# A graph layer over a dense adjacency matrix: one more block held in SBUF at each row's end, and the row's last sums moved to TensorE

### Which function is being tuned?

```python
def layer(x, A, W, b, gamma, beta):
    H = jnp.maximum(layernorm(x), 0.0)              # rows of 64
    A = A.at[idx, idx].add(1.0)
    d = jax.lax.rsqrt(A.sum(axis=1))
    out = (d[:, None] * A * d[None, :]) @ (H @ W + b)
    mean, var = out.mean(axis=0), out.var(axis=0)
    out = (out - mean) * jax.lax.rsqrt(var + 1e-5) * gamma + beta
    return x + jax.nn.leaky_relu(out, negative_slope=0.01)
```

### Which lines change?

`HELD` goes from 21 to 22: 68 blocks off the diagonal are kept instead of 66, and 52 are loaded twice instead of 54. At rows 4 to 7, 10 and 11, 22 slots are taken at the row's end instead of 21, and at row 8, 21 instead of 20; three or four of the 25 circulate there. Of the closing block TensorE now adds three quarters (`last_sums`) and VectorE one. From row 3 on, extra matmuls (`keep_clock`) whose results nobody reads run on TensorE: in rows 3 to 11 3, 8 or 14 of them ahead of the last sums, where the plan has TensorE idle for one, two or three loads, and six behind the degree where it is idle there; in all rows from 3 on two between the last sums and the degree. Those on `dps` add into columns 256 to 511 of that bank. The plan's durations are changed to match.

```diff
--- before.py
+++ after.py
@@ -11,7 +11,7 @@
 RB = TS // P
 HALF = TS // 2
 SLOTS = 25
-HELD = 21
+HELD = 22
 LATE_ROW = 13
 BANKS = 7
 RESTART_BANK = {0: 0, 1: 6}
@@ -100,7 +100,7 @@
                 step = new_step("tile", g, c, t)
                 nth += 1
                 step["block"] = nth
-                adds += 1 if nth == 1 else 2
+                adds += 1 if nth in (1, blocks) else 2
                 step["load"]["summed"] = adds
                 if nth == blocks:
                     step["load"]["split"] = g
@@ -123,8 +123,10 @@
     return steps
 
 
-LOAD, TURN, FIRST, ADD, CLOSE, FOLD, PIECE = 2.49, 2.6, 1.25, 2.5, 1.5, 0.75, 2.1
-PRODUCT, COLD, PART, DEGREE, SCALE = 1.97, 3.6, 2.9, 1.5, 2.8
+LOAD, TURN, FIRST, ADD, CLOSE, FOLD, PIECE = 2.49, 2.6, 1.25, 2.5, 0.8, 0.75, 2.1
+PRODUCT, COLD, SCALE = 1.97, 3.6, 2.8
+PART, PART_END, DEGREE = {True: 2.2, False: 3.6}, {True: 1.1, False: 1.9}, {True: 1.1, False: 1.9}
+CLOCK, CLOCK_ROWS = {3: 14, 2: 8, 1: 3}, range(3, 12)
 
 
 def make_plan(steps):
@@ -135,7 +137,7 @@
     for s in (*X_SLOTS, SCRATCH_SLOT):
         free_at[s] = 80.0
     occupant = {}
-    waiting, y_at, begun, parts_done = [], {}, set(), set()
+    waiting, y_at, begun, parts_done, warm = [], {}, set(), set(), {}
     now = dict(pe=0.0, dve=15.0, act=15.0, load=6.0)
 
     def row_of(u):
@@ -163,11 +165,15 @@
                     start, u = max(start, r), d
         waiting.remove(u)
         pe_order.append(u)
+        u["from"] = start
         if u["kind"] == "part":
-            now["pe"] = start + PART
+            idle = start - now["pe"] if u["g"] in CLOCK_ROWS else 0
+            u["ahead"] = max((n for n in CLOCK if idle > LOAD * n), default=0)
+            warm[u["g"]] = u["g"] >= CLOCK_ROWS[0]
+            now["pe"] = max(start + PART[warm[u["g"]]], u["landed"] + PART_END[warm[u["g"]]])
             parts_done.add(u["g"])
         elif u["kind"] == "deg":
-            now["pe"] = start + DEGREE
+            now["pe"] = start + DEGREE[warm[u["g"]]]
             y_at[u["g"]] = now["pe"] + SCALE
             if far_pieces(u["g"]):
                 now["dve"] = max(now["dve"], now["pe"] + 0.3)
@@ -240,7 +246,7 @@
             if step["closes_row"]:
                 g, at = step["g"], now["dve"]
                 half_landed = ld["land"] - LOAD / 2
-                waiting.append(dict(kind="part", g=g, seq=-2, ready=lambda at=half_landed: at))
+                waiting.append(dict(kind="part", g=g, seq=-2, landed=ld["land"], ready=lambda at=half_landed: at))
                 waiting.append(dict(kind="deg", g=g, seq=-1, ready=lambda g=g, at=at: at if g in parts_done else None))
         elif step["kind"] == "again":
             ld["sum_end"] = ld["land"]
@@ -248,6 +254,9 @@
     while waiting:
         assert pe_step(float("inf"))
     assert len(products) == G * G
+    for u, after in zip(pe_order, pe_order[1:]):
+        if u["kind"] == "deg":
+            u["idle"] = u["g"] in CLOCK_ROWS and after["from"] - u["from"] - DEGREE[True] > 2.0
     return products, pe_order, reserved
 
 
@@ -520,12 +529,21 @@
                                               start=opens and k == 0, stop=end and k == RB - 1)
                 mm.then_inc(used, 1)
 
-            def half_sum(g):
+            def keep_clock(n, into, alone):
+
+                for i in range(n):
+                    h = i % 2
+                    nc.tensor.matmul(into[F * h:F * (h + 1), HALF:2 * HALF], y[:, 0, :],
+                                     y[:, 0:RB, :].rearrange("p r f -> p (r f)"), start=alone, stop=alone)
+
+            def last_sums(g):
                 ld = closing_load[g]
                 wait_load(pe, ld)
                 if g >= 1:
                     pe.wait_ge(deg_ready, g)
-                for k in range(RB // 2):
+                for k in range(RB - 1):
+                    if k == 2:
+                        wait_rest(pe, ld)
                     for r in range(RB):
                         nc.tensor.matmul(dps[:, r:r + 1], tile(ld)[:, k, P * r:P * (r + 1)], ones[:, 0:1],
                                          start=k == 0 and r == 0, stop=False)
@@ -587,9 +605,20 @@
                 if kind == "product":
                     product(u)
                 elif kind == "part":
-                    half_sum(u["g"])
+                    free = u["g"] in CLOCK_ROWS
+                    if free:
+                        pe.wait_ge(x_ready, CH)
+                        pe.wait_ge(y_ready, 1)
+                    if free and u["ahead"]:
+                        wait_load(pe, loads[closing_load[u["g"]]["n"] - u["ahead"]])
+                        keep_clock(CLOCK[u["ahead"]], acc[LN_BANKS[1]], True)
+                    last_sums(u["g"])
+                    if u["g"] >= CLOCK_ROWS[0]:
+                        keep_clock(2, dps, False)
                 elif kind == "deg":
                     degree(u["g"])
+                    if u["g"] in CLOCK_ROWS and u["idle"]:
+                        keep_clock(6, acc[LN_BANKS[1]], True)
                 elif kind == "spread":
                     if swaps:
                         pe.wait_ge(other_stat, swaps)
@@ -677,10 +706,8 @@
                         link(nc.vector.tensor_tensor(rs[:], racc[:, 0], racc[:, 1], ALU.add))
                     if step["closes_row"]:
                         wait_rest(dve, ld)
-                        for k in range(2, RB):
-                            dve.wait_ge(summed, sums)
-                            nc.vector.tensor_tensor(rs[:], rs[:], tile(ld)[:, k], ALU.add).then_inc(summed, 1)
-                            sums += 1
+                        nc.vector.tensor_tensor(rs[:], rs[:], tile(ld)[:, RB - 1], ALU.add).then_inc(summed, 1)
+                        sums += 1
                         if pieces := far_pieces(g):
                             dve.wait_ge(far_done, step["fars"])
                             nc.vector.tensor_reduce(farsum[:, g % 2].unsqueeze(2),
```

### Where does the old version spend its time?

How to read it: one execution, slowest core, us unless ns; L and a number is a source line. 1 busy time by engine, 2 the same in 40 slices (tenths; PEclk the granted TensorE clock), 3 DMA queues, 4 the chain that set the end, 5 groups by cost and what they waited for, 6 DMA issues and landing times.

```text
span 815.9 us, 11697 instructions
## 1 busy us (share of the span) xinstructions
PE 604.1 (74%) x4836; PEld 467.6 (57%) x4836; DVE 527.1 (65%) x552; ACT 135.5 (17%) x181; POOL 65.6 (8%) x62
## 2 busy tenths in 40 slices
PE   0344556465656769797778896979898989999893
PEld 0233344253545657585657585858676666788661
DVE  1783874446465869898979889899999950100213
ACT  3704934342322020101010000000000000000102
POOL 0122010000000000100000101010100011111300
PEclk9999566868695959797969696989897989999997
DMA  9999999999999999999999999999999999999994
GB/s 370 422 419 420 421 420 420 422 418 420 403 423 414 420 412 415 412 417 415 419 391 422 371 415 367 414 415 408 420 420 421 418 419 421 420 419 422 420 419 164
DMA packets 50564, 332.31 MB, mean 407 GB/s; under 512 B 5456, under 2 KB 5712, under 8 KB 14416
## 3 DMA queue, kind: packets, MB, share of 16 engines
q1 hardware_dynamic: 50224, 331.37, 98.7%
q10 hardware_dynamic: 288, 0.20, 0.1%
HBM read 329.45 MB, written 2.10 MB: 406 GB/s over the span
## 4 chain that ended last, share of the span: by engine, by line
issue 32%; PE 25%; DVE 24%; DMA 14%; POOL 3%; ACT 1%; DVEq 0%; ACTq 0%; POOLq 0%; SPq 0%
PE acc L518 23%; DVE racc L670 19%; DMA tiles<-adjt_dram 13%; POOL tiles L467 2%; DMA tiles<-consts_dram 1%; PE dps L536 1%; POOL dinv L471 1%; DVE rs L682 1%; PE dps L545 1%; POOL y L475 1%; DVE tiles L710 1%; DVE tiles L701 1%; DVE tiles L703 0%; DVE rs L677 0%; PE acc L563 0%
## 5 line engine op out<-in xcount | busy, mean ns | idle before, releaser
L518 PE MATMUL acc<-tiles,y 128*64 128x256 f32 x4096 | 491.7, 400 | 40.9 <-POOL y L475 20.6
L670 DVE TENSOR_TENSOR racc<-racc,tiles 128x1024 f32<-128x1024 f32 x340 | 418.0, 1229 | 58.2 <-DMA tiles<-adjt_dram 37.5
L518 PEld LDWEIGHTS acc<-tiles,y 128*64 128x64 f32 x4096 | 356.3, 145 | 156.8 <-issue 49.5
L627 ACT ACTIVATE tiles<-tiles 128x2048 f32<-128x2048 f32 (+3 forms) x68 | 105.5, 1553 | 246.2 <-DMA tiles<-adj_dram 246.2
L530 PE MATMUL dps<-cst,tiles 128*128 128x1 f32 x256 | 49.9, 325 | 74.7 <-DMA tiles<-adjt_dram 74.7
L530 PEld LDWEIGHTS dps<-cst,tiles 128*128 128x128 f32 x256 | 48.8, 293 | 81.4 <-DMA tiles<-adjt_dram 81.4
L730 DVE TENSOR_TENSOR tiles<-acc,rs 128x256 f32<-128x256 f32 x16 | 6.7, 417 | 111.7 <-PE acc L518 111.7
L471 POOL TENSOR_TENSOR dinv<-deg,power 128x4 f32<-128x4 f32 x16 | 20.7, 1296 | 546.7 <-DVE deg L691 352.0
L536 PE MATMUL dps<-cst,rs 128*128 128x1 f32 x128 | 29.8, 354 | 26.5 <-DVE rs L682 26.5
L665 DVE TENSOR_TENSOR racc<-tiles 128x1024 f32<-128x1024 f32 x16 | 19.6, 1227 | 40.2 <-DMA tiles<-adjt_dram 39.6
L536 PEld LDWEIGHTS dps<-cst,rs 128*128 128x128 f32 x128 | 28.5, 328 | 27.7 <-DVE rs L682 27.7
(11 more groups left out here) (41 smaller groups left out, 150.2 us busy)
## 6 DMA issues: line engine op xcount, KB each, us to landing
tiles<-adjt_dram SPq DMA_DIRECT2D x239, 1024.0 KB, 15.5
tiles<-adj_dram SPq DMA_DIRECT2D x45, 1024.0 KB, 17.7
tiles<-adjt_dram SPq DMA_DIRECT2D x34, 512.0 KB, 16.0
tiles<-adj_dram SPq DMA_DIRECT2D x12, 768.0 KB, 15.1
tiles<-xn_dram SPq DMA_DIRECT2D x1, 2048.0 KB, 8.1
tiles<-xt_dram SPq DMA_DIRECT2D x2, 1024.0 KB, 17.6
out_dram<-tiles SPq DMA_DIRECT2D x4, 256.0 KB, 2.6
out_dram<-tiles SPq DMA_DIRECT2D x2, 512.0 KB, 2.7
```

The source lines that it names most:

```text
L518: mm = nc.tensor.matmul(row[F * h:F * (h + 1), :], y[:, RB * u["c"] + k, :], tile(ld)[:, k, HALF * h:HALF * (h + 1)], start=opens and k == ...
L627: last = nc.scalar.activation(piece(ld)[:, r], piece(ld)[:, r], ACT.Copy, accum_out=farpart[:, g % 2, k + r, at:at + 1])
L670: nc.vector.tensor_tensor(racc[:], racc[:], tile(ld)[:, 2 * a:2 * a + 2], ALU.add).then_inc(summed, 1)
```

### How fast was the old version?

| | |
|---|---|
| median of 3 executions | 816.93 us (816.64 to 818.3) |
| the profiled execution | 817.73 us, span 815.9 us |
| PE busy | 604.1 us (74%) |
| DVE busy | 527.1 us (65%) |
| ACT busy | 135.5 us (17%) |
| input DMA queue | 331.37 MB, 98.7% of 16 engines' span |
| mean granted TensorE clock | 0.861 of full speed |

### What happened to the run time?

New time over old: 1.0372, so slower.

| | before | after |
|---|---|---|
| median of 6 executions | 817.71 us (816.64 to 819.96) | 848.14 us (845.03 to 853.43) |
| span of the profiled execution | 815.9 us | 844.9 us |
| PE busy | 604.1 us | 668.3 us |
| DVE busy | 527.1 us | 521.0 us |

The ratio is 1.0372, with a 95% interval of 1.0338 to 1.0405: the kernel became slower by about 30 us.

What follows compares the result with a forecast made beforehand. The prediction took the kernel as bound by its input DMA, busy 98.7% of the span. 5.0 us from reads, 0 to 2 us from gaps and under 1 us lost to collisions took 816.9 to about 812 us, range 807 to 819.

Steps and rivals of the forecast that it cites:

- Two reads fewer save 5.0 us: Input DMA queue: two block reads of 1.05 MB go, 2.5 us each at 420 GB/s, 5.0 us of queue time.
- A lost slot costs up to 2.5 us at each of six row ends: Input queue at six row ends: one slot fewer circulates, which alone would lengthen each gap by up to 2.5 us.
- The row end gets 2.9 us shorter and so pays for the slot: Chain from fold to next loads: about 2.9 us saved a row end against 2.5 us for the slot; gaps nearly unchanged.
- the first: VectorE at the row end: one of the two adds after the fold goes, saving 0.70 us.
- the second: Degree matmuls at the row end: 1.86 us at clock 0.50 take about half with the clock up, 0.9 us.
- the third: First products after the degree, which ran at clock 0.50 to 0.75, gain perhaps 1.3 us more.
- The extra matmuls bring the clock up: TensorE at row ends: raised clock speeds degree matmuls and first products; extra matmuls colliding with products lose under 1 us.
- The other way that the forecast named: Row ends: clock not held up, lost slot costs 1.8 us at each of six, 10.8 against 5.0; slower had chance 0.19.

### Why was the prediction wrong?

The forecast was a gain of 5 us, to 812 us; the kernel took 848.14 us, 30 us more than before. The cause has two parts of like size, each shown by itself. Holding 22 of the 25 slots instead of 21, and nothing else, gave 830.84 us, 12.2 us more than the 818.67 us of the kernel before in the same series. The new row end (three quarters of the closing block on TensorE, and the extra matmuls) with 21 slots held gave 833.38 us, 14.7 us more. Together that is 26.9 us of the 30. In both cases the time goes into the input queue, which stands idle behind row ends because no slot is free. The gaps, (420 - GB/s) / 420 of each stretch of 10 us between 100 and 720 us that moved less than 420 GB/s, add up to 11.6 us before, 29.6 us with the slot alone, 23.1 us with the row end alone and 44.8 us with both.

- **Two reads fewer save 5.0 us: right.** The bytes fell from 331.37 to 329.27 MB, and with the slot alone the gaps grew by 18.0 us and the time by only 12.2 us, 5.8 us less.

- **A lost slot costs up to 2.5 us at each of six row ends: right in kind, too small in sum.** Counted row by row with the same formula, each row as one stretch from about 6 us before the end of its degree to the same point of the next row, the slot alone lengthened the gaps behind the six row ends by 1.1 to 2.9 us, 12.0 us together (8.1 to 20.1). But the gaps grew behind other rows too: behind row 3 from 0.1 to 1.0 us, behind row 9, where 21 slots are held as before, from 1.2 to 2.5, and behind row 12 from 0.8 to 2.5. Rows 3 and 12 also hold one block more (21 slots instead of 20, and 20 instead of 19), and row 10 now begins with no piece for ScalarE, whose slot comes free without a product. These reasons are read from the order of loads and were not run by themselves. The sum of all gaps grew by 18.0 us, where the forecast had at most 15.

- **The row end gets 2.9 us shorter and so pays for the slot: wrong, and this is the step that failed.** It had three terms: the first was booked on the wrong engine, the second at the wrong clock, and the third was about half too large. The first, 0.70 us for one add less on VectorE, left out that the quarter goes to TensorE. Before, TensorE's 8 one-column matmuls for the closing block (two records each, 3.57 us) ended ahead of VectorE and cost nothing; with the quarter moved and no extra matmuls the 12 of them took 5.25 us, at half clock, at every row end from 3 to 11, and ended last. Then, at row 11, the degree (TensorE's sum of `rs` over the partitions) ended 5.0 us after the start of the fold (VectorE's sum of its two accumulators) with 21 slots held and 5.3 us with 22, where it was 4.1 us before, and the kernel took 824.55 and 843.56 us. That is 5.9 us over the kernel before, and 12.7 us over the slot alone: with 21 held the gaps grew by 6.0 us (11.6 to 17.6), with 22 by 14.4 us (29.6 to 44.0), as they would if fewer row ends had a slot to spare. The plan's new durations, which might have been blamed, changed nothing (818.27 us by themselves, ratio 0.9998).

With the whole change the same shows row by row. Where the extra matmuls had the clock up during the sums (rows 3, 5, 6, 7 and 10), the degree did end 2.9 to 3.8 us after the fold instead of 4.1, but that paid for next to nothing: the gaps behind these five rows came to 12.4 us, with the slot alone to 13.0. Behind rows 4, 8, 9, 11, 12 and 13, whose sums took 4.05 to 5.28 us, they came to 28.3 us, with the slot alone to 13.3. So in these two profiles the loss over the slot alone stands behind the row ends with slow sums. These are the stretches of row 10 (clock up during the sums) and row 11 (half clock), first in the changed kernel, then with the slot alone; GB/s is the last column:

```profile
472.00:520.00 48.00, 39.88 (x318) 30.64 (x315) 40.48 (x35) 0.26 (x1) 1.81 (x2) 0.86 0.92 380
520.00:568.00 48.00, 41.80 (x334) 33.35 (x334) 36.07 (x31) 0.26 (x1) 2.64 (x2) 0.86 0.87 352
...
464.00:509.00 45.00, 36.01 (x288) 28.75 (x288) 37.62 (x33) 0.26 (x1) 2.87 (x2) 0.84 0.92 375
509.00:554.00 45.00, 39.43 (x322) 31.61 (x322) 37.80 (x33) 0.27 (x1) 1.75 (x2) 0.88 0.92 377
```

By the formula that is 4.6 and 7.8 us in the changed kernel, 4.8 and 4.6 us with the slot alone.

- **The extra matmuls bring the clock up, so that the degree halves to 0.9 us and the first products gain 1.3 us, for under 1 us of collisions: wrong for the degree and the collisions, half for the products.** They ran on TensorE for 47.5 and 12.4 us in all, as the groups of the changed kernel show (busy us, mean ns of one, idle before):

```profile
L536 PE MATMUL acc<-y 128*64 128x256 f32 x228 | 47.5, 584 | 35.4 <-DMA tiles<-adjt_dram 35.4
L536 PE MATMUL dps<-y 128*64 128x256 f32 x52 | 12.4, 570 | 0.0
```

Its timeline at two row ends shows what they gave and took, at row 5 with 14 of them ahead of the sums, at row 8 with none (start us, us, instruction; L536 are the extra ones, L548 the three quarters, L554 the degree, L527 products; two records for each matmul):

```profile
250.34 4.84 PE L536 MATMUL acc<-y 128*64 128x256 f32 x28 [3.12 <-DMA tiles<-adjt_dram]
256.56 2.84 PE L548 MATMUL dps<-cst,tiles 128*128 128x1 f32 x24 [1.37 <-DMA tiles<-adjt_dram]
259.33 0.65 PE L536 MATMUL dps<-y 128*64 128x256 f32 x4
259.91 1.40 PE L554 MATMUL dps<-cst,rs 128*128 128x1 f32 x8
261.24 2.83 PE L536 MATMUL acc<-y 128*64 128x256 f32 x12
263.85 10.94 PE L527 MATMUL acc<-tiles,y 128*64 128x256 f32 x84
...
384.07 5.25 PE L548 MATMUL dps<-cst,tiles 128*128 128x1 f32 x24 [7.00 <-DMA tiles<-adjt_dram]
389.25 1.12 PE L536 MATMUL dps<-y 128*64 128x256 f32 x4
390.30 1.87 PE L554 MATMUL dps<-cst,rs 128*128 128x1 f32 x8
392.10 2.83 PE L536 MATMUL acc<-y 128*64 128x256 f32 x12
394.71 12.09 PE L527 MATMUL acc<-tiles,y 128*64 128x256 f32 x100
```

At row 5 the sums took 2.84 us, so the clock was up, and by the degree it was falling (1.40 us); at row 8 sums and degree ran at half clock throughout. The degree still took 1.87 us at seven of the nine row ends from row 3 to 11, as before the change (1.86). The first four products (64 records) behind the degrees of rows 3 to 11 took 8.5 us on average instead of 9.2, a gain of 0.7 us where the forecast had 1.3. The two extras between sums and degree took about 1 us on the path there, and the six behind the degree ran for 2.83 us, at the moment when a product should free the first slot: at rows 5 and 8 the products start 2.5 us after the degree's end, where in the kernel before they started 2.1 us behind it at row 5, waiting for y, and 0.3 us behind it at row 8. So the six were nearly hidden at row 5 and cost 2.2 us at row 8. Taking all extra matmuls out made the kernel faster by 8.8 us with 21 slots held (833.38 to 824.55 us) and by about 5 us with 22 (848.14 to 843.56 us), where the forecast had under 1 us for them.

From 520 to 525 us, in the last sums of row 11, two extra matmuls and the beginning of the degree, TensorE is busy for 5.00 of 5.00 us at a granted clock of 0.50 (1.2 GHz), and only in the stretch from 530 us on, with products since 526.38 us, is the clock 0.99. The Trainium skill says of this clock, in "TensorE: Matmul & The Clock Gate", Part 1, that "the default state is throttled, and activity releases the throttle." The trace agrees where products run (0.99 from 530 us on); in the sums of row 11 the clock stayed at 0.50 with a full record.

- **The other way that the forecast named, 822.7 us, had a reason that holds in part, and too small a price.** It said that the clock is not held up through the row end and that the slot then costs 1.8 us at each of six row ends. It still booked the 0.70 us of VectorE's add as a gain, where the row end without the extra matmuls was about 1 us longer (5.0 and 5.3 us at row 11 instead of 4.1), and it had no cost for the extra matmuls on the path.

### What carries over to other kernels?

When a step is moved from one engine to another, price it on the engine that receives it, at the clock that the rows show for that stretch, and ask which engine then ends last; a saving on the engine that gave it away is worth nothing if the other becomes the last. Where a queue lives on a few circulating buffers, holding one more costs up to about one transfer time (2.5 us) at every point where none is spare, here 1.1 to 2.9 us at each of six row ends and 18 us of idle queue in all against 5 us of reads saved. Dummy matmuls to hold a clock must not stand between the last input and the work that frees buffers: the six behind the degree held up row 8's products by 2.2 us.

### What did the runs show of the hardware?

TensorE's record can be full while its granted clock stays at 0.50: from 520 to 525 us, mostly in the sums of row 11, it was busy for 5.00 of 5.00 us at that clock. The same 12 one-column matmuls (x24) took 5.25 us at row 8, after TensorE had waited for 7.00 us, and 2.84 us at row 5, where 14 matmuls of 256 columns ran ahead of them. At the end of row 4, where they were preceded by 14 such matmuls as well, they took 4.05 us and the clock was at 0.50 in the stretch behind them (the last row; the clock is its third column from the end):

```profile
205.10 4.93 PE L536 MATMUL acc<-y 128*64 128x256 f32 x28 [3.11 <-DMA tiles<-adjt_dram]
211.28 4.05 PE L548 MATMUL dps<-cst,tiles 128*128 128x1 f32 x24 [1.26 <-DMA tiles<-adjt_dram]
...
215.00:220.00 5.00, 5.00 (x24) 3.45 (x26) 0.16 (x1) 4.14 (x6) 1.46 (x2) 0.50 0.78 272
```

So the same sequence had the clock up through the sums at row 5 and lost it during them at row 4. What decides between the two was not found.
